# VectorE's own counter in the head loop replaced by drains, one behind each group of instructions

## The chip, the cores and the metric

The kernel runs on one core of one Trainium2 chip. The metric is device time in microseconds (us) of one execution. The kernel before takes 3127.12 us, the median of three runs (3123.65 to 3127.17).

## The reference, cut to what matters

A graph attention layer, a log-domain linear layer, a second graph attention layer and a product-key memory attention are applied in turn to 2048 rows of 128 numbers, each with a layer norm ahead and a sum onto the rows. The change touches the last one alone. Cut to it:

```
q = (x @ Wq) * DIM ** -0.5                          # per head, 8 heads
sim = per half p of 2: (x @ Wq_pk)[p] . pk_keys[p]  # 128 scores per half
scores, idx = top_k(sim, 16)                        # of each half
score = scores[0][:, None] + scores[1][None, :]     # 256 sums of pairs
final, pk_idx = top_k(score, 16); w = softmax(final)
ind = idx[0] + 128 * idx[1], at pk_idx, + head * 16384
k = sum_k w[k] * keys_table[ind[k]]                 # 16 rows gathered
v = sum_k w[k] * values_table[ind[k]]
out = softmax(causal(q @ k.T)) @ v @ Wo             # summed over the heads
```

## The kernel before, in words

The first part (about a tenth of the time: layer norms, both graph layers, the linear layer) is not touched. Then comes the head loop: 8 heads, each with 16 tiles of 128 rows, 128 steps in all. The first head and the last stand unrolled, the six between are one hardware loop.

Each engine has its own program in `with nc.Block()`, in an order written by hand; semaphores tie them together. In step t of a head:

- GpSimd (`gather`, L235 to L245) waits until the row numbers of a tile are ready (`rows_full`) and a slot of the ring is free (`slot_free`, ring of 4), and issues 16 indirect DMAs, one for each of the 16 rows that every one of the 128 partitions picks. Each has 128 rows of 1 KB (key and value side by side).
- VectorE (`step`) does two things interleaved. It finds the row numbers of tile t + 2 (`find_start` to `look_up_5`): the top 16 of each half, the 54 sums that can be among the best (`find_pairs`), their top 16 (`find_best`...), and then by comparing, multiplying and adding (`look_up_2`, `look_up_3`, `look_up_4`, each over 16 x 54 elements) the number of the row. And it adds up the 16 gathered rows of tile t with their weights (`sum_rows`, k = 0 to 15, into two accumulators by turns), 256 wide. Beside these it takes the row maximum of the scores of tile t - 1 (`score_max`), the weights of tile t + 1 (`weigh`) and the projected output of tile t - 2 (`add_out`), and puts the sum of the accumulators to the keys and values (`add_sums`).
- TensorE projects tile t + 3, turns and multiplies the probabilities of tile t - 1 (`values`), turns the keys of tile t (`turn_keys`) and makes its scores (`scores`, which grow with t). ScalarE copies PSUM and takes exponentials.

Results pass between engines through semaphores: `look_up_5` raises `rows_full`, the gathers raise `gathered`, `add_sums` raises `kv_full`, `score_max` raises `nmax_full`, the projection raises `proj_full`.

VectorE's own order: an instruction doesn't see the result of one just ahead of it by order alone. In the kernel before each instruction of VectorE adds one to a semaphore of its own, `dve_done`, and `c.one()` counts along as the program is built. An instruction that reads or overwrites an earlier result waits until `dve_done` has the number of that earlier one:

```
dve.wait_ge(dve_done, n1)
n3 = sum_rows(t, 3)
```

Mostly the awaited instruction is two or more back, so that the sums and the search hide each other's latency. At each end of a head the counter is set back.

Of the kernel before, what the change touches and what calls it, by code (L numbers as in the profile page):

```python
# [16 lines left out]
P = 128  # L17
# [20 lines left out]
RING = 4  # L38

# [21 lines left out]
def build(nc, x_d, adj_d, wg_d, watt_d, aatt_d, wffn_d, bffn_d, wgat_d, agat_d, wpkq_d, pkk_d, table_d, wo_d, out_d):  # L61
    with ExitStack() as ctx:
# [190 lines left out]
        def _(dve):  # L253
# [296 lines left out]

            def find_start(t):

                s = t % 2

                dve.wait_ge(sim_sb, 1)
                dve.sem_inc(sim_sb, -1)
                dve.sem_inc(bank0_free, 1)
                for p in range(2):
                    v.max(half[:, p, 0, 0:8], sim[:, s, p * NKEY:(p + 1) * NKEY]).then_inc(dve_done, c.one())

            def find_replace(t):
                s = t % 2
                for p in range(2):
                    one = sim[:, s, p * NKEY:(p + 1) * NKEY]
                    v.match_replace(simr[:, p, :], half[:, p, 0, 0:8], one, LOWEST).then_inc(dve_done, c.one())
                for p in range(2):
                    one = sim[:, s, p * NKEY:(p + 1) * NKEY]
                    v.max_index(pos[:, p, 0:8], half[:, p, 0, 0:8], one).then_inc(dve_done, c.one())

            def find_second(t):  # L570
                for p in range(2):
                    v.max(half[:, p, 0, 8:16], simr[:, p, :]).then_inc(dve_done, c.one())

            def find_index(t):
                for p in range(2):
                    v.max_index(pos[:, p, 8:16], half[:, p, 0, 8:16], simr[:, p, :]).then_inc(dve_done, c.one())

            def find_rows(t):
                v.tensor_copy(half[:, 0, 1, :], pos[:, 0, :]).then_inc(dve_done, c.one())
                v.tensor_scalar(half[:, 1, 1, :], pos[:, 1, :], float(NKEY), hoff[:, 0:1], ALU.mult, ALU.add).then_inc(dve_done, c.one())  # L580

            def find_pairs(t):

                at = 0
                for i0, n, w in STAIRS:
# [3 lines left out]
                    v.tensor_tensor(out, first, second, ALU.add).then_inc(dve_done, c.one())  # L589
                    at += n * w  # L590

            def find_best(t):
                v.max(best[:, t % 2, 0:8], cand[:, 0, :]).then_inc(dve_done, c.one())  # L593

            def find_best_replace(t):
                v.match_replace(candr[:, :], best[:, t % 2, 0:8], cand[:, 0, :], LOWEST).then_inc(dve_done, c.one())
                v.max_index(bpos[:, 0:8], best[:, t % 2, 0:8], cand[:, 0, :]).then_inc(dve_done, c.one())
                v.tensor_scalar(nbest[:, t % 2:t % 2 + 1], best[:, t % 2, 0:1], -1.0, None, ALU.mult).then_inc(dve_done, c.one())
# [4 lines left out]
            def find_best_index(t):  # L603
                v.max_index(bpos[:, 8:16], best[:, t % 2, 8:16], candr[:, :]).then_inc(dve_done, c.one())

            def look_up_1(t):
                v.tensor_copy(bposf[:, :], bpos[:, :]).then_inc(dve_done, c.one())

            def look_up_2(t):
                v.tensor_tensor(pick[:, :, :], bposf[:, :].unsqueeze(2).to_broadcast([P, TOPK, NCAND]),  # L610
                                     iota[:, :].unsqueeze(1).to_broadcast([P, TOPK, NCAND]), ALU.is_equal).then_inc(dve_done, c.one())

            def look_up_3(t):
                v.tensor_tensor(pick[:, :, :], pick[:, :, :],
                                     cand[:, 1, :].unsqueeze(1).to_broadcast([P, TOPK, NCAND]), ALU.mult).then_inc(dve_done, c.one())

            def look_up_4(t):
                v.tensor_reduce(rowf[:, :], pick[:, :, :], X, ALU.add).then_inc(dve_done, c.one())
# [4 lines left out]
            def weigh(t):  # L623
# [3 lines left out]
                v.reciprocal(wrec[:, t % 2:t % 2 + 1], wsum[:, t % 2:t % 2 + 1]).then_inc(dve_done, c.one())  # L627
                dve.wait_ge(dve_done, c.n)
                v.tensor_scalar(wgt[:, t % 4, :], wexp[:, t % 2, :], wrec[:, t % 2:t % 2 + 1], None, ALU.mult).then_inc(dve_done, c.one())

            def find_all(t):
                for f in (find_start, find_replace, find_second, find_index, find_rows, find_pairs, find_best,
                          find_best_replace):
                    f(t)
                    dve.wait_ge(dve_done, c.n)
                find_best_second(t)

                v.tensor_copy(bposf[:, 0:8], bpos[:, 0:8]).then_inc(dve_done, c.one())
                dve.wait_ge(dve_done, c.n)
                find_best_index(t)  # L640
                dve.wait_ge(dve_done, c.n)
                for f in (look_up_1, look_up_2, look_up_3, look_up_4):
                    f(t)
                    dve.wait_ge(dve_done, c.n)
                look_up_5(t)

            def sum_rows(t, k):
# [3 lines left out]
                if k < 2:  # L651
                    v.tensor_scalar(a, row, w, None, ALU.mult).then_inc(dve_done, c.one())  # L652
                else:
                    v.scalar_tensor_tensor(a, row, w, a, ALU.mult, ALU.add).then_inc(dve_done, c.one())  # L654
                return c.n
# [9 lines left out]
            def add_out(t):  # L665
# [3 lines left out]
                v.reciprocal(prec[:, t % 4:t % 4 + 1], psum_row[:, t % 4:t % 4 + 1]).then_inc(dve_done, c.one())  # L669
                dve.wait_ge(dve_done, c.n)  # L670
# [7 lines left out]

            def step(h, t, first, last):
                a = (t + 2) % T  # L680
                find = not (last and t >= T - 2)
                prev = not (first and t == 0)
                if t == T - 2 and find:
                    v.tensor_scalar(hoff[:, :], hoff[:, :], float(NKV), None, ALU.add).then_inc(dve_done, c.one())
                if find:
                    find_start(a)
                dve.wait_ge(dve_done, c.n)
# [11 lines left out]
                dve.wait_ge(dve_done, n1 - 2)  # L699
                if find:  # L700
                    find_second(a)
                dve.wait_ge(dve_done, n1 - 1)
                n2 = sum_rows(t, 2)
                dve.wait_ge(dve_done, n1)
                n3 = sum_rows(t, 3)
                if prev and (t - 1) % T < 8:
                    score_max((t - 1) % T)
                if find:
                    dve.wait_ge(dve_done, n2 - 1)
                    find_index(a)  # L710
                dve.wait_ge(dve_done, n2)
                n4 = sum_rows(t, 4)
                dve.wait_ge(dve_done, n3)
                n5 = sum_rows(t, 5)
                if prev and (t - 1) % T >= 8:
                    score_max((t - 1) % T)
                if find:
                    dve.wait_ge(dve_done, n4 - 1)
                    find_rows(a)
                dve.wait_ge(dve_done, n4)  # L720
                n6 = sum_rows(t, 6)
                dve.wait_ge(dve_done, n5)
                n7 = sum_rows(t, 7)
                if not (last and t >= T - 1):
                    weigh((t + 1) % T)
                if find:
                    dve.wait_ge(dve_done, n6 - 1)
                    find_pairs(a)
                dve.wait_ge(dve_done, n6)
                n8 = sum_rows(t, 8)  # L730
                dve.wait_ge(dve_done, n7)
# [530 lines left out]
```

## Time and profile before

| what | before |
|---|---|
| median of 3 runs | 3127.12 us |
| profiled execution, span from first to last instruction | 4087.1 us |
| VectorE busy | 2320.4 us |
| GpSimd busy | 2019.0 us |
| TensorE busy | 1677.6 us |
| ScalarE busy | 748.5 us |
| first gather to last gather | 399.4 to 4035.2 us |

The profiled execution has no time of its own outside its span in what is shown; the span is taken as its time. It is 960 us longer than the median of the runs, so times inside it have to be read with care: durations of single instructions and the order of events, rather than shares. In the tables a line such as L654 is a line of the kernel before; "idle before" is the time in which the engine did nothing ahead of that instruction, and the name behind the arrow is what ended it (a name with q is the engine's sequencer: a wait or a step of a semaphore).

### The profile page before, as it was taken

Reading aid. Unit: us, or ns where it says so; the run is one execution under the profiler, and the core shown is the slowest. Engines: PE = TensorE matmul, PEld = TensorE weight load, DVE = VectorE, ACT = ScalarE, POOL = GpSimd, SP = SyncE. Lnnn points to the kernel's source line nnn. Section 1 sums busy time; section 2 is a strip of 40 time slices with the busy share of each in tenths; the row PEclk is TensorE's granted clock in tenths of the full one; section 3 lists DMA queues with packets and bytes.
Section 4 is the critical chain, followed back from the end, with each engine's and each line's share of the span. In section 5 each row is a group of like instructions: output and inputs, shape, how many; then the busy total and the mean of one; then the engine's idle time right before and its main releaser. Section 6 shows DMA issues by size and latency. Waiting matters only on the chain. (4 is left out here: it accounts for less than half of the span.)

```text
span 4087.1 us, 30985 instructions
## 1 busy us (share of the span) xinstructions
PE 1677.6 (41%) x7360; PEld 1258.2 (31%) x7360; DVE 2320.4 (57%) x8139; ACT 748.5 (18%) x1761; POOL 2019.0 (49%) x2061
## 2 busy tenths in 40 slices
PE   4666233443344334343343434343334334343345
PEld 3656122332233223232222222232223223232224
DVE  5687555566555656466554665455545555456554
ACT  3656011121111111111111111110111111111112
POOL 0000665646555466546555465546545465545553
PEclk8878556675666556665666556665667556665567
DMA  3200222222222222222222222222222222222221
GB/s 104 78 1 9 85 81 74 84 58 81 76 77 74 65 81 80 73 59 84 77 72 78 65 81 76 73 66 82 72 68 69 65 81 77 83 59 78 73 80 52
DMA packets 107936, 291.19 MB, mean 71 GB/s; under 512 B 34080, under 2 KB 39712, under 8 KB 105760
## 3 DMA queue, kind: packets, MB, share of 16 engines
q0 software_dynamic: 98304, 268.57, 22.9%
q1 hardware_dynamic: 8496, 20.97, 1.5%
q14 instruction: 95, 0.78, 0.1%
q8 instruction: 33, 0.54, 0.1%
q10 hardware_dynamic: 1008, 0.33, 0.1%
HBM read 288.69 MB, written 1.05 MB: 71 GB/s over the span
## 5 line engine op out<-in xcount | busy, mean ns | idle before, releaser
L242 POOL DMA_INDIRECT ring<-table,rows x2048 | 2017.2, 985 | 2015.3 <-POOLq L240 1391.6
L654 DVE SCALAR_TENSOR_TENSOR acc<-ring,wgt,acc 128x256 f32<-128x256 f32 x1792 | 807.1, 474 | 37.1 <-DVE best L593 11.5
L1189 PE MATMUL ps<-pts,work 128*128 128x128 f32 x2176 | 459.8, 380 | 508.7 <-PEq L1187 256.9
L1189 PEld LDWEIGHTS ps<-pts,work 128*128 128x128 f32 x2176 | 412.2, 283 | 563.4 <-issue 561.7
L1161 PE MATMUL ps<-work,qT 128*128 128x512 f32 (+3 forms) x576 | 360.7, 774 | 121.6 <-issue 78.2
L1175 PE MATMUL ps<-ident,work 128*128 128x128 f32 x1088 | 240.9, 375 | 375.0 <-PEq L1170 170.9
L661 DVE TENSOR_REDUCE nmax<-ps 128x1 f32<-128x128 f32 (+15 forms) x128 | 164.9, 1288 | 305.7 <-DVEq L660 259.3
L1175 PEld LDWEIGHTS ps<-ident,work 128*128 128x128 f32 x1088 | 184.3, 196 | 436.7 <-issue 436.7
L971 ACT ACTIVATE pts<-ps 128x512 f32<-128x512 f32 (+2 forms) x320 | 167.0, 533 | 822.3 <-ACTq L970 635.5
L669 DVE RECIPROCAL prec<-psum_row 128x1 f32<-128x1 f32 x127 | 19.7, 155 | 500.1 <-DVEq L668 472.1
L1197 PE MATMUL ps<-wo,oT 128*128 128x128 f32 x256 | 85.4, 430 | 445.5 <-issue 213.3
L1147 PE MATMUL ps<-keyd,qpk 128*128 128x256 f32 x256 | 114.3, 538 | 369.7 <-PEq L1146 189.7
L652 DVE TENSOR_SCALAR acc<-ring,wgt 128x256 f32<-128x256 f32 x256 | 86.2, 377 | 286.1 <-DMA ring<-table,rows 277.2
L1161 PEld LDWEIGHTS ps<-work,qT 128*128 128x128 f32 x576 | 144.5, 274 | 287.9 <-issue 287.9
L1153 PE MATMUL ps<-ident,work 128*128 128x128 f32 x128 | 50.7, 396 | 388.7 <-PEq L1151 293.2
L1197 PEld LDWEIGHTS ps<-wo,oT 128*128 128x128 f32 x256 | 55.7, 271 | 474.2 <-issue 474.2
L945 ACT ACTIVATE qpk<-ps 128x128 f32<-128x128 f32 x128 | 35.5, 277 | 798.5 <-ACTq L944 571.2
L963 ACT ACTIVATE work<-ps,nmax 128x128 f32<-128x128 f32 (+15 forms) x128 | 149.0, 1164 | 136.6 <-ACTq L961 99.1
L1147 PEld LDWEIGHTS ps<-keyd,qpk 128*128 128x128 f32 x256 | 49.1, 240 | 395.3 <-issue 395.3
L1153 PEld LDWEIGHTS ps<-ident,work 128*128 128x128 f32 x128 | 23.5, 184 | 407.4 <-issue 407.3
L975 ACT ACTIVATE oT<-ps 128x128 f32<-128x128 f32 x128 | 35.5, 277 | 597.3 <-ACTq L974 527.3
L980 ACT ACTIVATE work<-ps 128x128 f32<-128x128 f32 x128 | 35.5, 277 | 596.4 <-ACTq L979 499.9
(196 smaller groups left out, 2997.4 us busy)
## 6 DMA issues: line engine op xcount, KB each, us to landing
ring<-table,rows POOLq DMA_INDIRECT x2048
staged<-adj_in SPq DMA_DIRECT2D x16, 1024.0 KB, 4.8
wpkq<-w_pkq SPq DMA_DIRECT2D x8, 128.0 KB
out<-xs SPq DMA_DIRECT2D x1, 832.0 KB, 4.4
keyd<-pk_keys SPq DMA_DIRECT2D x16, 32.0 KB
wo<-w_o SPq DMA_DIRECT2D x8, 64.0 KB
out<-xs SPq DMA_DIRECT2D x1, 192.0 KB, 2.1
watt<-w_att ACTq DMA_DIRECT2D x1, 64.0 KB, 5.6
```

The costliest lines, as they stand in the source:

```text
L242: nc.gpsimd.indirect_dma_start(ring[:, t % RING, k, :], None, table_d, bass.IndirectOffsetOnAxis(ap=rows[:, t % RING, k:k + 1], axis=0),). ...
L652: v.tensor_scalar(a, row, w, None, ALU.mult).then_inc(dve_done, c.one())
L654: v.scalar_tensor_tensor(a, row, w, a, ALU.mult, ALU.add).then_inc(dve_done, c.one())
L661: v.reduce_max(nmax[:, t % 2:t % 2 + 1], ps[:, 4:8, :].rearrange("p b n -> p (b n)")[:, 0:(t + 1) * P], X, negate=True).then_inc(nmax_full, 1)
L963: s.activation(prob[:, t % 2, 0:L], ps[:, 4:8, :].rearrange("p b n -> p (b n)")[:, 0:L], ACT.Exp, bias=nmax[:, t % 2:t % 2 + 1], accum_out ...
L971: s.activation(pts[:, (parity + b) % 2, 0:n * P], ps[:, 2 + (parity + b) % 2, 0:n * P], ACT.Copy).then_inc(pt_sb, 1)
L1147: m.matmul(ps[:, 0, 2 * P:4 * P], qpk[:, :], keyd[:, :], start=True, stop=True).then_inc(sim_full, 1)
L1153: m.transpose(ps[:, 2, 0:P], kv[:, t, 0:D], ident[:, :]).then_inc(kt_full, 1)
L1161: m.matmul(ps[:, 4 + at // 512, 0:w], qT[:, t % 8, :], kT[:, at:at + w], start=True, stop=True)
L1175: ins = m.transpose(ps[:, 2 + (parity + b) % 2, j % 4 * P:(j % 4 + 1) * P], prob[:, t % 2, j * P:(j + 1) * P], ident[:, :])
L1189: ins = m.matmul(ps[:, 1, 0:P], kv[:, j, D:2 * D], pts[:, (parity + b) % 2, j % 4 * P:(j % 4 + 1) * P], start=(j == 0), stop=(j == t))
L1197: m.matmul(ps[:, 1, P:2 * P], oT[:, :], wo[:, :], start=True, stop=True).then_inc(proj_full, 1)
```

## The change

The counter `dve_done` goes from the head loop, with each `then_inc` and each wait on it. In its place stands `settle()`, which is `v.drain()`: VectorE's sequencer goes on only when all instructions ahead have finished. The program of a step is put into groups, inside which nothing depends on anything else of the group, with one drain behind each. Sums come in pairs (`sum_pair`). Of a step that finds rows, 14 drains are issued. Four things are also moved: the reciprocal of `add_out` (`add_out_1`, with its wait for `proj_full`) stands ahead of the wait for the gathered rows; the reciprocal of `weigh` stands ahead of sums 6 and 7; all 16 sums end before `find_best_index`, and `slot_free` is raised there; `add_sums` stands ahead of `look_up_2` rather than behind `look_up_5`. The copy of the 16 positions to float is two copies of 8. `AHEAD` is 2, as the distance was before. Cut to its core:

```diff
+            def settle():
+                v.drain()
...
             def find_replace(t):
                 s = t % 2
                 for p in range(2):
                     one = sim[:, s, p * NKEY:(p + 1) * NKEY]
-                    v.match_replace(simr[:, p, :], half[:, p, 0, 0:8], one, LOWEST).then_inc(dve_done, c.one())
-                for p in range(2):
-                    one = sim[:, s, p * NKEY:(p + 1) * NKEY]
-                    v.max_index(pos[:, p, 0:8], half[:, p, 0, 0:8], one).then_inc(dve_done, c.one())
+                    v.match_replace(simr[:, p, :], half[:, p, 0, 0:8], one, LOWEST)
+                    v.max_index(pos[:, p, 0:8], half[:, p, 0, 0:8], one)
...
             def find_best_index(t):
-                v.max_index(bpos[:, 8:16], best[:, t % 2, 8:16], candr[:, :]).then_inc(dve_done, c.one())
+                v.tensor_copy(bposf[:, 0:8], bpos[:, 0:8])
+                v.max_index(bpos[:, 8:16], best[:, t % 2, 8:16], candr[:, :])
             def look_up_1(t):
-                v.tensor_copy(bposf[:, :], bpos[:, :]).then_inc(dve_done, c.one())
+                v.tensor_copy(bposf[:, 8:16], bpos[:, 8:16])
...
+            def sum_pair(t, k):
+                sum_rows(t, k)
+                sum_rows(t, k + 1)
+            def find_all(t):
+                find_start(t)
+                settle()
+                for f in (find_replace, find_second, find_index, find_rows, find_pairs, find_best, find_best_replace,
+                          find_best_second):
+                    f(t)
+                    v.drain()
+                for f in (find_best_index, look_up_1, look_up_2, look_up_3, look_up_4):
+                    f(t)
+                    settle()
+                look_up_5(t)
...
                 if find:
                     find_start(a)
-                dve.wait_ge(dve_done, c.n)
+                settle()
                 if find:
                     find_replace(a)
+                if out:
+                    add_out_1((t - 2) % T)
                 dve.wait_ge(gathered[t % RING], h * (16 * TOPK * (T // RING)) + 16 * TOPK * (t // RING + 1))
-                sum_rows(t, 0)
-                n1 = sum_rows(t, 1)
-                if not (first and t < 2):
-                    add_out((t - 2) % T)
+                sum_pair(t, 0)
+                settle()
+                if out:
+                    add_out_2((t - 2) % T)
...
                 if find:
                     find_second(a)
-                dve.wait_ge(dve_done, n1 - 1)
-                n2 = sum_rows(t, 2)
-                dve.wait_ge(dve_done, n1)
-                n3 = sum_rows(t, 3)
+                sum_pair(t, 2)
                 if prev and (t - 1) % T < 8:
                     score_max((t - 1) % T)
+                settle()
...
+                sum_pair(t, 12)
+                settle()
                 if find:
                     find_best_second(a)
+                sum_pair(t, 14)
+                settle()
+                dve.sem_inc(slot_free, 1)
                 if find:
                     find_best_index(a)
+                    settle()
                     look_up_1(a)
                 if t > 0:
                     add_sums(t)
+                if find:
+                    settle()
+                    look_up_2(a)
+                    settle()
+                    look_up_3(a)
+                    settle()
+                    look_up_4(a)
+                    settle()
+                    look_up_5(a)
```

## Rows read from the trace of the kernel before

**Rows 1.** The page: span and busy time by engine.
```profile
span 4087.1 us, 30985 instructions
PE 1677.6 (41%) x7360; PEld 1258.2 (31%) x7360; DVE 2320.4 (57%) x8139; ACT 748.5 (18%) x1761; POOL 2019.0 (49%) x2061
```

**Rows 2.** Waits of GpSimd, the longest: what waited for what, total us, times, longest.
```profile
POOL ring L242 <- POOLq L240: 1391.6, 64, 396.7
```

**Rows 3.** Waits of VectorE, the two longest in total.
```profile
DVE prec L669 <- DVEq L668: 472.1, 28, 25.9
DVE acc L652 <- DMA ring<-table,rows: 277.2, 56, 12.2
```

**Rows 4.** Timeline of TensorE: start us, us, engine, line, instruction, idle before.
```profile
1269.20 0.76 PE L1189 MATMUL ps<-pts,work 128*128 128x128 f32 x2 [15.84 <-issue]
```

**Rows 5.** Gathers: groups by line (busy us, mean ns), then line L242's min/median/max ns.
```profile
L242 POOL DMA_INDIRECT ring<-table,rows x2048 | 2017.2, 985 | 2015.3 <-POOLq L240 1391.6 <-issue 620.4 <-DVE rows L621 2.7
...
L242 POOL DMA_INDIRECT ring<-table,rows x2048: 940/946/1893, 399.4 to 4034.2; - x187
```

**Rows 6.** Timeline of GpSimd: first gather, three of one lot, the last.
```profile
399.38 1.10 POOL L242 DMA_INDIRECT ring<-table,rows  x1 [396.66 <-POOLq L240]
...
2029.20 0.94 POOL L242 DMA_INDIRECT ring<-table,rows  x1 [12.76 <-POOLq L240]
...
2040.86 1.52 POOL L242 DMA_INDIRECT ring<-table,rows  x1 [0.30 <-issue]
2042.68 1.06 POOL L242 DMA_INDIRECT ring<-table,rows  x1 [0.30 <-issue]
...
4034.21 0.94 POOL L242 DMA_INDIRECT ring<-table,rows  x1 [0.30 <-issue]
```

**Rows 7.** Line L242 in two stretches: stretch, us, GpSimd busy, clock, DMA share, GB/s.
```profile
2029.15:2050.05 20.90, 16.22 (x16) 0.80 0.34 95
2050.25:2070.05 19.80, 15.11 (x16) 0.59 0.37 106
```

**Rows 8.** Timeline of VectorE through one step and into the next.
```profile
2024.59 1.05 DVE L610 TENSOR_TENSOR pick<-bposf,iota 128x864 f32<-128x864 f32 x1
2025.56 0.48 DVE L654 SCALAR_TENSOR_TENSOR acc<-ring,wgt,acc 128x256 f32<-128x256 f32 x1
2025.95 1.05 DVE L614 TENSOR_TENSOR pick<-pick,cand 128x864 f32<-128x864 f32 x1
2027.04 1.05 DVE L618 TENSOR_REDUCE rowf<-pick 128x16 f32<-128x864 f32 x1
2028.12 0.17 DVE L621 CAST rows<-rowf 128x16 uint32<-128x16 f32 x1
2028.24 0.43 DVE L677 TENSOR_TENSOR work<-acc 128x256 f32<-128x256 f32 x1
...
2030.16 0.60 DVE L652 TENSOR_SCALAR acc<-ring,wgt 128x256 f32<-128x256 f32 x2
...
2044.04 0.21 DVE L621 CAST rows<-rowf 128x16 uint32<-128x16 f32 x1
...
2051.91 0.69 DVE L652 TENSOR_SCALAR acc<-ring,wgt 128x256 f32<-128x256 f32 x2 [5.74 <-DMA ring<-table,rows]
```

**Rows 9.** Groups by line, shapes apart: score_max at its widest, and one narrower.
```profile
L661 DVE TENSOR_REDUCE nmax<-ps 128x1 f32<-128x2048 f32 x8 | 18.3, 2292 | 29.8 <-DVEq L660 29.8
...
L661 DVE TENSOR_REDUCE nmax<-ps 128x1 f32<-128x1152 f32 x8 | 10.9, 1357 | 3.6 <-issue 2.6 <-PE ps L1165 0.8 <-DVEq L660 0.2
```

**Rows 10.** Timeline of VectorE: its last two instructions.
```profile
4084.05 0.16 DVE L806 RECIPROCAL prec<-psum_row 128x1 f32<-128x1 f32 x1 [11.46 <-DVEq L805]
4084.25 0.35 DVE L808 SCALAR_TENSOR_TENSOR xs<-ps,prec,xs 128x128 f32<-128x128 f32 x1
```

**Rows 11.** VectorE's sequencer, lines L62 and L805: min/median/max ns, first and last start.
```profile
L62 DVEq DRAIN  x1: 391/391/391, 4084.3 to 4084.3; - x1
...
L805 DVEq EVENT_SEMAPHORE  x1: 21/21/21, 4083.9 to 4083.9; - x1
```

More of the change, by code:

```diff
@@ L631, in find_all @@
[L631 to L645, printed above, removed]
+                v.reciprocal(wrec[:, t % 2:t % 2 + 1], wsum[:, t % 2:t % 2 + 1])
@@ L651, in sum_rows @@
                 if k < 2:
[L652 to L655, printed above, removed]
+                    return v.tensor_scalar(a, row, w, None, ALU.mult)
+                return v.scalar_tensor_tensor(a, row, w, a, ALU.mult, ALU.add)
             def score_max(t):
@@ L679, in step @@
             def step(h, t, first, last):
-                a = (t + 2) % T
-                find = not (last and t >= T - 2)
+                a = (t + AHEAD) % T
+                find = not (last and t >= T - AHEAD)
                 prev = not (first and t == 0)
-                if t == T - 2 and find:
-                    v.tensor_scalar(hoff[:, :], hoff[:, :], float(NKV), None, ALU.add).then_inc(dve_done, c.one())
+                out = not (first and t < 2)
+                weigh = not (last and t >= T - AHEAD + 1)
@@ L715, in step @@
                 if prev and (t - 1) % T >= 8:
                     score_max((t - 1) % T)
+                settle()
                 if find:
-                    dve.wait_ge(dve_done, n4 - 1)
                     find_rows(a)
[L720 to L725, printed above, removed]
+                if weigh:
+                    weigh_1((t + AHEAD - 1) % T)
@@ L782, in _ @@
             dve.sem_inc(bank1_free, 1)
-            find_all(0)
-            weigh(0)
-            find_all(1)
-            dve.wait_ge(dve_done, c.n)
-            dve.sem_inc(dve_done, -c.n)
-            c.n = 0
+            for t in range(AHEAD):
+                find_all(t)
+                if t < AHEAD - 1:
+                    weigh_1(t)
+                    v.drain()
+                    weigh_2(t)
             for t in range(T):
                 step(0, t, True, False)
-            dve.wait_ge(dve_done, c.n)
-            dve.sem_inc(dve_done, -c.n)
-            c.n = 0
             with dve.Fori(1, HEADS - 1) as h:
@@ L796, in _ @@
                     step(h, t, False, False)
-                dve.wait_ge(dve_done, c.n)
-                dve.sem_inc(dve_done, -c.n)
-                c.n = 0
             for t in range(T):
                 step(HEADS - 1, t, False, True)
-            add_out(T - 2)
+            add_out_1(T - 2)
+            v.drain()
+            add_out_2(T - 2)
             score_max(T - 1)
-            dve.wait_ge(proj_full, 1)
-            dve.sem_inc(proj_full, -1)
-            v.reciprocal(prec[:, 3:4], psum_row[:, 3:4]).then_inc(dve_done, c.one())
-            dve.wait_ge(dve_done, c.n)
+            add_out_1(T - 1)
+            v.drain()
             v.scalar_tensor_tensor(xs[:, T - 1, :], ps[:, 1, P:2 * P], prec[:, 3:4], xs[:, T - 1, :],
```

96 lines of the change are left out of this document (34 added, 62 removed).

## The prediction

> **What bounds the kernel now.** I read the page first, then the waits of GpSimd and of VectorE, then the gathers one by one beside VectorE's timeline. On the page no engine is busy for more than 57% of the span [rows 1], so the bound is a chain, and the chain that ended last says nothing (it holds VectorE's last two instructions only). The trouble is that the profiled execution took 4087 us and the timed ones 3127. What is missing from the timed ones? GpSimd's waits show it: 1391.6 us ahead of gathers in 64 places, of which 396.7 us are the wait for the first [rows 2]. The other 995 us lie in 63 places inside the head loop, about every second lot of 16 gathers. Taken away, 4087 - 995 = 3092 us are left, within 35 us of the median. In those places VectorE waits for TensorE's projection, 472.1 us in 28 places [rows 3], and TensorE for its part has long gaps that no wait explains, such as 15.84 us ahead of 1269.20, while a lot was being issued [rows 4]. I take these gaps for something that recording adds, and the timed executions for ones in which GpSimd issues lot behind lot. That is an inference, and a rival below drops it.
>
> The second way to the same picture: a gather takes 0.946 us in the median and 0.30 us pass to the next [rows 5, 6], so 16 take 20.0 us. Beside an idle VectorE a lot is 19.8 us and 0.25 us of gap; beside a working one it is 20.9 us, 21.1 from start to start [rows 7]. With 399.4 us ahead of the first gather and 52 us behind the last (4087.1 less 4035.2) [rows 1, 6], 128 lots of 20.0 give 3011 us and 128 of 21.1 give 3152 us. The median lies between; it wants (3127.1 - 451.3) / 128 = 20.9 us a lot. I can read what little launch adds out of no row, and leave it at nothing.
>
> So what has the change to beat? Two loops compete. GpSimd's own is 20.9 us a step. The other spans two steps: row numbers out at 2028.29, the lot starts 0.9 later at 2029.20, ends at 2050.05, its rows are used at 2051.91 (1.9 later), and the row numbers of the tile two on are out 14.1 us behind the start of the sums (2030.16 to 2044.25) [rows 6, 7, 8]. Together 0.9 + 20.9 + 1.9 + 14.1 = 37.8 us against 2 x 20.9 = 41.8. VectorE has 4.0 us to spare in two steps. Its own work, from one set of row numbers to the next, is 2044.04 - 2028.12 = 15.9 us against 20.9 [rows 8].
>
> **The change part by part.** *The counter goes.* An increment and a fused wait take no time of their own in the rows: L654 starts at 2025.56 while L610 runs until 2025.64, each with its wait and its increment [rows 8]. I count their removal at nothing; either end of a bound would be zero, since the engine had not stopped.
>
> *Drains come.* No drain of VectorE stands inside its work, so I bound one. With no stall the next instruction starts 0.08 us before the end of the last (the pair above). With a wait for the instruction just ahead it starts 0.04 us behind its end: L614 ends at 2027.00, L618 starts at 2027.04 [rows 8]. The drain at the program's end began about when L808 did, took 0.391 us, and so ended 0.04 to 0.14 us behind L808's end at 4084.60 [rows 10, 11]. Then the sequencer, which could not run ahead, must bring the next instruction: from the end of L805's semaphore step at 3.92 to L806's start at 4.05 (all plus 4080) are 0.08 to 0.18 us, the first start being printed to a tenth [rows 10, 11]. I take 0.05 + 0.09 = 0.14 us from end to start; the bounds are 0.04 (as cheap as a wait) and 0.32. Against overlapped work a drain costs 0.14 + 0.08 = 0.22 us, where a dependent wait stood only 0.10.
>
> Of the 14 drains 13 lie between the start of the sums and the row numbers. In that stretch five places had a dependent wait already (behind L669 and L627, ahead of L604, L618 and L621 by the code; the rows show L618 and L621): 13 x 0.22 - 5 x 0.12 = 2.3 us. *Moves.* `add_sums` comes inside the stretch (0.43 us) [rows 8], the reciprocal of `add_out` leaves it (0.16) [rows 10]; the split copy and the step of `slot_free`, behind a drain now and no longer hidden, add 0.1. Net 0.3 us, so the stretch goes from 14.1 to 16.7. The two-step loop becomes 37.8 + 2.6 = 40.4 us, still under 41.8. The row step had a score maximum of 1.36 us; the widest takes 2.29 [rows 9], which makes 41.3, 0.5 us short of the bound. VectorE's own step becomes 15.9 + 2.6 + 0.1 = 18.6, at most 19.5, under 20.9. GpSimd's issue covers all of it. By the bounds of a drain the stretch grows by 13 x 0.12 - 5 x 0.12 + 0.3 = 1.3 us or by 13 x 0.40 - 5 x 0.12 + 0.3 = 4.9, and the loop takes 39.1 to 42.7.
>
> *Waits moved ahead.* The wait for `proj_full` now stands before the gathered rows are waited for, and behind it on VectorE are sums 0 and 1 and all the rest. VectorE idles there anyway (5.74 us for the gather at 2051.91) [rows 8], so it costs nothing unless the projection comes over 5 us late. `slot_free` rises some 5 us earlier; with 4 slots nobody waits for it. `kv_full` rises 16.7 - 4.3 = 12.4 us behind the start of the sums (two products and a reduction of 1.05 us each, three drains and the last cast follow it), where it stood at 14.3. TensorE gets its keys 2 us earlier, which is worth nothing while gathers set the pace.
>
> *Off the loop.* Ahead of the first gather `find_all(0)` has 14 places that waited and now drain: 14 x 0.10 = 1.4 us, with nothing beside them. Behind the last gather the sums end later by some 1.3 us, but TensorE is still at tile 14 then; only the drains between reciprocal and sum of the last `add_out`s show, 2 x 0.10. With half of the hidden 1.3 I add 2 to 3 us in all: 3127 + 3 = 3130 us.
>
> *The price of gathers.* The gather at 2040.86 took 1.52 us and the next 1.06, beside L610 and L614, which read two tensors [rows 6, 8]. Mean less median over all gathers is 39 ns, 80 us in all [rows 5]. The longest, 1.893 us, is 0.947 over the median, under the 1.05 us of one such instruction [rows 5, 8]: it looks as if a gather waits out the instruction it meets, and no more. The change has the same instructions of that kind, with the same lengths, so I leave the price of a lot at 20.9.
>
> The Trainium skill speaks against any care about semaphores: its page "VectorE: DVE Perf Modes", section "The DRAIN you can't avoid", says that each operation starts only when the pipe is empty, and that leaving out increments saves nothing. The rows disagree with the first (0.08 us of overlap); with it a drain would cost 0.14 us rather than 0.22 and the loop would be 39.7, the forecast the same.
>
> **The rivals.** *Slower, the two-step loop takes over.* Mechanism: each drain empties engine and sequencer, and row numbers come late for the lot. It decides once the stretch grows by more than 4.0 us, that is at 0.33 us a drain, or at 3.1 us in the steps with the widest score maximum, where I have 2.6. For it: the upper bound of a drain is beyond that, and VectorE has other waits in the stretch (it waits for TensorE 28 times in the profile). Against it: the last drain ended close behind its instruction. With the loop 1 us over in half of the 64 pairs the time is 3130 + 32 = 3162; with 2 us over in all, 3258.
>
> *Faster, the gathers are held up less.* If VectorE holds GpSimd off for a whole run of two-tensor instructions (sum 14, L610, sum 15, L614, 2.8 us without a pause), drains break that run up. The two long gathers of the rows lost 0.57 + 0.11 = 0.68 us; half of that over 128 steps is 44 us: 3086. For it: the long gathers stand just there. Against it: the longest of 2048. The Trainium skill, "SBUF — State Buffer", section "SBUF: two separate sides", has an exclusive lock held for the whole instruction of VectorE with two SBUF inputs; by that rule a break between instructions frees nothing, and the trace's longest gather agrees.
>
> *Faster, TensorE's delay is real.* If a part of the waits of [rows 2] is in the timed runs too, keys that come 2 us earlier shorten it. The timed runs have at most 3127 - 3011 = 116 us over bare gathers; 2 us in a fifth of the steps are 50 us, 3080.
>
> *It does not do what it says* (drains as cheap as waits): nothing is lost, 3127.
>
> **How the numbers follow.** What a measurement of this kernel can tell from no change is about 0.2%, 6 us. Gathers go on setting the pace: 60%, predicted 3130 us, its own range 3115 to 3145, of which 0.37 falls within 0.2%, 0.15 above and 0.08 below by a shift of where gathers meet VectorE (0.05 us a lot is 6 us). Two-step loop: 20%, all slower. Gathers held up less 12%, TensorE's delay 8%, all faster. Sum: faster 0.28, same 0.37, slower 0.35. The range takes in the larger part of either side: 3092 to 3180.
>
> **What would show it.** In the trace after: an instruction behind a drain starts some 0.14 us behind the end of the one ahead (0.22 us later than overlapped); the stretch from the first sum to the row numbers is 16.5 to 17 us in a step with a score maximum of 1.36; a lot beside a working VectorE still 20.8 to 21.2; GpSimd, where no recording gap interferes, has 0.3 us ahead of each lot. I am wrong if a drain costs over 0.33 us, if lots beside VectorE change by over 0.1 us, or if the span changes through GpSimd's waits while the times follow it.

## The result, and the profile after

The changed kernel is slower: 3156.27 us, median of 4 runs (3150.90 to 3157.53), against 3126.29 for the kernel before (3123.65 to 3127.17). The ratio is 1.0097, with a 95% interval of 1.0083 to 1.0111: 30 us more, five times what can be told from no change. The profiled execution took 3156.09 us, its span 3154.2.

The page after, its counterpart to [rows 1]:

```profile
span 3154.2 us, 32777 instructions
PE 1582.3 (50%) x7360; PEld 1216.4 (39%) x7360; DVE 2418.2 (77%) x8265; ACT 758.2 (24%) x1761; POOL 2091.1 (66%) x2061
```

The gathers by line and by minimum, median and maximum (as [rows 5]), and then GpSimd's waits (as [rows 2]):

```profile
L243 POOL DMA_INDIRECT ring<-table,rows x2048 | 2089.2, 1020 | 1022.5 <-issue 623.3 <-POOLq L241 398.9 <-DVE rows L625 0.3
...
L243 POOL DMA_INDIRECT ring<-table,rows x2048: 942/947/1797, 401.6 to 3113.5; - x187
...
POOL ring L243 <- issue: 623.3, 2046, 0.3
POOL ring L243 <- POOLq L241: 398.9, 1, 398.9
```

After the one wait for the first row numbers GpSimd never waits again: 2046 pauses of 0.30 us each. So no drain delays a lot by coming late with row numbers; the lot itself got longer. The trace of before that the prediction used has 995 us of idle GpSimd, so a second trace of the unchanged kernel was taken (label b_same below; 3122.8 us for that execution). Its page, gathers and waits:

```profile
span 3120.9 us, 30985 instructions
...
L242 POOL DMA_INDIRECT ring<-table,rows x2048 | 2059.8, 1006 | 1019.8 <-issue 623.6 <-POOLq L240 396.1
...
L242 POOL DMA_INDIRECT ring<-table,rows x2048: 942/946/1844, 398.9 to 3081.4; - x187
...
POOL ring L242 <- issue: 623.6, 2047, 0.3
POOL ring L242 <- POOLq L240: 396.1, 1, 396.1
```

The two spans differ by 33.3 us. From the first gather's start to the last one's end are 3082.3 - 398.9 = 2683.4 us before and 3114.4 - 401.6 = 2712.8 after: 29.4 of the 33.3. Busy time of the gathers grew by 2089.2 - 2059.8 = 29.4 and the pauses between them not at all (623.6 and 623.3). The rest is 2.7 us ahead of the first gather and 1.2 behind the last. **The whole change is in the mean length of a gather, 1006 to 1020 ns, while the median stayed at 946.** Some gathers are held up, and after the change more of them, or longer.

Which ones? One step of VectorE in the trace after, and GpSimd in the same stretch:

```profile
1229.00 0.76 DVE L641 TENSOR_SCALAR acc<-ring,wgt 128x256 f32<-128x256 f32 x2 [3.23 <-DMA ring<-table,rows]
...
1231.27 0.95 DVE L648 TENSOR_REDUCE nmax<-ps 128x1 f32<-128x768 f32 x1
...
1235.62 0.87 DVE L642 SCALAR_TENSOR_TENSOR acc<-ring,wgt,acc 128x256 f32<-128x256 f32 x2
...
1240.66 0.42 DVE L665 TENSOR_TENSOR work<-acc 128x256 f32<-128x256 f32 x1
1241.16 1.06 DVE L614 TENSOR_TENSOR pick<-bposf,iota 128x864 f32<-128x864 f32 x1
1242.30 1.06 DVE L618 TENSOR_TENSOR pick<-pick,cand 128x864 f32<-128x864 f32 x1
1243.43 1.05 DVE L622 TENSOR_REDUCE rowf<-pick 128x16 f32<-128x864 f32 x1
1244.56 0.25 DVE L625 CAST rows<-rowf 128x16 uint32<-128x16 f32 x1
```

```profile
1236.22 1.08 POOL L243 DMA_INDIRECT ring<-table,rows  x1 [0.30 <-issue]
...
1240.11 0.95 POOL L243 DMA_INDIRECT ring<-table,rows  x1 [0.30 <-issue]
1241.36 1.68 POOL L243 DMA_INDIRECT ring<-table,rows  x1 [0.30 <-issue]
1243.35 0.95 POOL L243 DMA_INDIRECT ring<-table,rows  x1 [0.30 <-issue]
```

The gather at 1241.36 starts 0.20 us into L614, which ends at 1242.22, and ends at 1243.04: 0.82 us behind L614. The one at 1236.22 starts inside a sum that ends at 1236.49 and ends at 1237.30: 0.81 behind it. The one at 1240.11 starts 0.10 us behind the end of a sum, and the one at 1243.35 starts 0.01 us before L618 ends and then stands beside L622, which reads one tensor; both take 0.95. The first of them also shows that only its start counts: L665 reads two tensors and starts while it runs, and doesn't hold it. The rule that comes out of this: **a gather that starts inside a VectorE instruction reading two tensors from SBUF is put off to that instruction's end, and then takes about 0.81 us more.** As a free one takes 0.946, only what remains of the instruction beyond 0.14 us is lost. Very near the instruction's start the rule is not sharp: with one margin of 0.03 us there for all traces it gives the lengths of the gathers within 19 to 76 ns rms in twelve of the thirteen traces, with the margin and the 0.81 us fitted to each trace within 7 to 44; in the thirteenth (b_split4) it is off by over 170 ns rms either way.

The same step before:

```profile
1218.89 0.74 DVE L652 TENSOR_SCALAR acc<-ring,wgt 128x256 f32<-128x256 f32 x2 [5.68 <-DMA ring<-table,rows]
...
1221.18 0.95 DVE L661 TENSOR_REDUCE nmax<-ps 128x1 f32<-128x768 f32 x1
...
1228.96 1.05 DVE L610 TENSOR_TENSOR pick<-bposf,iota 128x864 f32<-128x864 f32 x1
1229.93 0.48 DVE L654 SCALAR_TENSOR_TENSOR acc<-ring,wgt,acc 128x256 f32<-128x256 f32 x1
1230.33 1.05 DVE L614 TENSOR_TENSOR pick<-pick,cand 128x864 f32<-128x864 f32 x1
...
1232.50 0.21 DVE L621 CAST rows<-rowf 128x16 uint32<-128x16 f32 x1
```

```profile
1228.99 1.84 POOL L242 DMA_INDIRECT ring<-table,rows  x1 [0.31 <-issue]
1231.14 1.06 POOL L242 DMA_INDIRECT ring<-table,rows  x1 [0.30 <-issue]
```

Here too gathers are held in the look-up: the one at 1228.99 starts 0.03 us into L610 and ends 0.82 us behind its end, the one at 1231.14 starts inside L614. So the question is only how much is lost in each place. Summed over all 2048 gathers, as what each takes beyond 0.945 us, with "look-up" those that start beside the instructions that write `pick`:

| kernel | median us (ratio) | span | lost by gathers | in the look-up | elsewhere, mostly sums |
|---|---|---|---|---|---|
| before (b_same) | 3126.29 | 3120.9 | 124.5 | 83.4 | 41.1 |
| after | 3156.27 (1.0097) | 3154.2 | 153.9 | 89.1 | 64.8 |

153.9 - 124.5 is the 29.4 us again. Why the phase moved (the moment of a gather's start within the VectorE instruction that it meets) is what the experiments ask. Two things tie the two engines together. The first sum waits for the last row, which is usable 1.83 us behind the lot's end, when the next lot's first gather is 1.53 us old. That alone would not fix the phase: from the first sum to L614 the 126 steps take anything from 11.1 to 13.8 us, two distances of gathers. But each hold sets the beat anew. A gather held by a sum ends 0.81 us behind that sum, the next one starts 0.30 later, and then one starts every 1.25 us while none is held. In the step shown the last sum that held a gather ends at 1236.49, so gathers start 1.12 us behind it (1237.61), and at 2.37, 3.62 and 4.87; L614 starts 4.67 us behind it, and the gather at 1241.36 falls 0.20 us inside. In 84 of the 126 steps of this trace a gather starts 0.2 us into L614.

### The profile page after: what moved, and what is told of

Same layout as the page of the kernel before. It is cut to its first block and busy times, and to the rows that moved or that the text cites. A ratio compares the mean times of both kernels' runs of the same rounds, so it can differ in the third digit from the quotient of the medians.

```text
span 3154.2 us, 32777 instructions
## 1 busy us (share of the span) xinstructions
PE 1582.3 (50%) x7360; PEld 1216.4 (39%) x7360; DVE 2418.2 (77%) x8265; ACT 758.2 (24%) x1761; POOL 2091.1 (66%) x2061
## 3 DMA queue, kind: packets, MB, share of 16 engines
q1 hardware_dynamic: 8496, 20.97, 1.9%
HBM read 288.69 MB, written 1.05 MB: 92 GB/s over the span
## 5 line engine op out<-in xcount | busy, mean ns | idle before, releaser
L243 POOL DMA_INDIRECT ring<-table,rows x2048 | 2089.2, 1020 | 1022.5 <-issue 623.3
L642 DVE SCALAR_TENSOR_TENSOR acc<-ring,wgt,acc 128x256 f32<-128x256 f32 x1792 | 775.5, 474 | 1.8 <-issue 1.0
L1169 PE MATMUL ps<-pts,work 128*128 128x128 f32 x2176 | 426.0, 363 | 33.8 <-PEq L1167 33.0
L1141 PE MATMUL ps<-work,qT 128*128 128x512 f32 (+3 forms) x576 | 294.3, 649 | 65.3 <-PEq L1138 65.3
L1141 PEld LDWEIGHTS ps<-work,qT 128*128 128x128 f32 x576 | 119.3, 228 | 187.8 <-issue 187.8
L648 DVE TENSOR_REDUCE nmax<-ps 128x1 f32<-128x128 f32 (+15 forms) x128 | 164.2, 1283 | 14.1 <-DVEq L647 14.1
L614 DVE TENSOR_TENSOR pick<-bposf,iota 128x864 f32<-128x864 f32 x128 | 135.6, 1060 | 11.9 <-issue 0.4
L618 DVE TENSOR_TENSOR pick<-pick,cand 128x864 f32<-128x864 f32 x128 | 135.5, 1058 | 12.0 <-issue 3.0
L622 DVE TENSOR_REDUCE rowf<-pick 128x16 f32<-128x864 f32 x128 | 134.7, 1052 | 9.4
L1068 PE MATMUL ps<-work 128*128 128x128 f32 x1024 | 137.4, 278 | 1.4 <-PEq L1065 0.7
L1068 PEld LDWEIGHTS ps<-work 128*128 128x128 f32 x1024 | 125.0, 193 | 6.9 <-issue 6.9
```

What stands on the lines that cost most here:

```text
L243: nc.gpsimd.indirect_dma_start(ring[:, t % RING, k, :], None, table_d, bass.IndirectOffsetOnAxis(ap=rows[:, t % RING, k:k + 1], axis=0),). ...
L618: v.tensor_tensor(pick[:, :, :], pick[:, :, :], cand[:, 1, :].unsqueeze(1).to_broadcast([P, TOPK, NCAND]), ALU.mult)
L642: return v.scalar_tensor_tensor(a, row, w, a, ALU.mult, ALU.add)
L648: v.reduce_max(nmax[:, t % 2:t % 2 + 1], ps[:, 4:8, :].rearrange("p b n -> p (b n)")[:, 0:(t + 1) * P], X, negate=True).then_inc(nmax_full, 1)
L1068: ins = m.matmul(ps[:, OUT_BANKS[t % 4], 0:D], ptg[:, n % 3, i * P:(i + 1) * P], hB[:, j, :], start=(j == 0), stop=(j == T - 1))
L1141: m.matmul(ps[:, 4 + at // 512, 0:w], qT[:, t % 8, :], kT[:, at:at + w], start=True, stop=True)
```

## The experiments

Names beginning with a_ are built on the kernel after, those with b_ on the kernel before. Ratios are to the kernel before, run on the same chip. Expectations stand as they were written.

**Drains or order: a_counter and b_drains.** The first keeps the new order and puts the counter back; the second keeps the old order and makes each wait on the counter a drain, 31 in a step.

```diff
 # a_counter: kernel after, and then_inc(dve_done, c.one()) on each of its instructions
             def settle():
-                v.drain()
+                dve.wait_ge(dve_done, c.n)
 # b_drains: kernel before, each instruction without its increment
-                dve.wait_ge(dve_done, n1 - 1)
+                v.drain()
```

> The order of the changed kernel, with the own counter back in place of its drains inside the steps (each group waits until all of VectorE's instructions so far are counted; the two searches ahead of the loop keep their drains). Theory M (a gather whose start falls on a running two-tensor instruction of VectorE is put off to that instruction's end, and the new order makes more such meetings; the drain itself is not what costs): by counting meetings over the changed kernel's records with every gap behind a group cut from 74 to 34 ns, 128 lots take 2674 to 2676 us against 2673 to 2679 for the changed kernel and 2644 for the kernel before, so the time stays within 8 us of 3156. Rival D (the drains cost the 30 us, each emptying engine and sequencer on the way to the row numbers): the time comes back to within 6 us of 3127.

> The order of the kernel before, with a drain in the place of every own wait of a step (31 a step instead of 14). A drain costs 0.074 us from end to start in the trace of the changed kernel, 0.155 against overlapped work, so the stretch from the first sum to the row numbers grows from 14.1 to about 18.3 us and the two-step loop to 0.9 + 21.0 + 1.9 + 18.3 = 42.1 us, just where two lots are (42.0). Theory M: GpSimd still waits for little (under 0.5 us a step), and the time moves by the meetings: counted over the records of before with 74 ns at each wait, 128 lots take 41 to 46 us more: 3165 to 3185, with some steps bound by the loop on top. Rival D (each drain costs about 30 us / (128 x 14) = 17 ns of the step): 128 x 31 x 0.017 = 67 us more, 3193. Rival O (the order alone is what costs): 3127 to 3133.

Measured: a_counter 3123.19 us, 0.9991 (0.9982 to 1.0000; 11 runs, 3114.5 to 3127.5, of which the profiled one was the fastest); b_drains 3228.42, 1.0327 (1.0313 to 1.0341). My figure for a_counter, which counted meetings beforehand, missed by 33 us, and the rival's (within 6 us of 3127) came true: taken alone, this run speaks for the rival, and only the runs below, with more work or without a drain, tell the two apart. The count had put the shift behind each group at 40 ns, while from the last sum that held a gather to the look-up there are 4.36 us in this trace and 4.67 in that of the kernel after (medians), which moves a gather's start from 0.5 us inside the look-up to 0.2. So the moves alone cost nothing in sum, and the drains bring the 33 us. In the profile of a_counter gathers lose 56.6 us in the look-up and 58.1 elsewhere. Taken as two steps: the new order moves 17 us of loss onto the sums and takes 27 off the look-up, 10 us less in all in these two profiles; the drains then bring back 32.5 in the look-up and 6.7 in the sums. b_drains came out above every figure written down (at most 3185 by Theory M, 3193 by Rival D), since in it the other bound shows as well. GpSimd's waits there:

```profile
POOL ring L242 <- issue: 635.9, 2017, 1.5
POOL ring L242 <- POOLq L240: 454.9, 30, 398.6
```

29 lots came late, by 56 us together, with a stretch from first sum to row numbers of 18.7 us in the median (20.7 at most); gathers lost 155.7 us, 31 more than before. With 12 us more in the short pauses that makes up the 100 us by which first gather to last gather grew (2783.5 against 2683.4).

**Is it what drains cost, or where they put the look-up? a_split4, b_split4, a_late256.** Two take the long instructions away: the comparison and the product over 16 x 54 are cut in four pieces each. The third gives VectorE more work: one idle reduction of 256 columns ahead of the look-up.

```diff
 # a_split4, b_split4: look_up_2, and look_up_3 in the same way
+                for k in range(0, TOPK, LOOK):      # LOOK = 4
+                    v.tensor_tensor(pick[:, k:k + LOOK, :], ..., ALU.is_equal)
 # a_late256: kernel after
                     settle()
+                    v.tensor_reduce(junk[:, :], aT[:, 0:256], X, ALU.add)
                     look_up_2(a)
```

> The changed kernel, with the two long two-tensor instructions of the look-up (16 x 54 elements, 1.06 us each) cut into four of 4 x 54 each; the output is the same. VectorE works some 0.6 us a step longer. Theory M: what a gather can lose falls from 0.9 to about 0.2 us at those instructions; counted over the records, 128 lots take 55 to 71 us less: 3085 to 3101. Rival L (the lock is held over a run of such instructions with no pause between them, however they are cut): no gain, 3150 to 3160. Rival W (VectorE's own work or the two-step loop is the bound): 0.6 us a step more for half or all of the steps, 3190 to 3230.

> The kernel before, with the same cut of the two look-up instructions into four each (sum 15 stays between them). Theory M: counted over the records of before, 128 lots take 41 to 45 us less: 3080 to 3086. Rival L: 3120 to 3130. Rival W: 3165 or more.

> The changed kernel, with one idle instruction of VectorE more ahead of look_up_2 (a maximum-like reduction of 256 numbers into a tile nobody reads, some 0.34 us): the look-up starts that much later in each step. Theory M (what counts is where a gather starts relative to the long two-tensor instructions): in the changed kernel 114 of 128 lots have a gather that starts early inside L614 and loses 0.67 us; moved by 0.34 us the loss becomes another one; counted over the records the time falls by 30 to 75 us, 3080 to 3126, though VectorE does more. Rival D (VectorE's time up to the row numbers is what costs): 0.34 us a step more, half or all of it in the time: 3178 to 3200. If neither holds the time stays at 3156.

Measured: a_split4 3096.91, 0.9901 (0.9886 to 0.9916); a_late256 3094.33, 0.9896 (0.9880 to 0.9913); b_split4 3173.81, 1.0146 (1.0130 to 1.0161), a plain miss: Rival W had 3165 or more, but its mechanism isn't there either, since GpSimd waits only 4.5 us for row numbers behind the first lot. **The kernel after with 0.42 us of useless work added to each step is 62 us faster.** If drains cost by their own length, more work on VectorE could not help. The look-up of a_late256, VectorE and then GpSimd:

```profile
1218.68 0.42 DVE L754 TENSOR_REDUCE junk<-aT 128x1 f32<-128x256 f32 x1
1219.01 1.05 DVE L615 TENSOR_TENSOR pick<-bposf,iota 128x864 f32<-128x864 f32 x1
1220.14 1.07 DVE L619 TENSOR_TENSOR pick<-pick,cand 128x864 f32<-128x864 f32 x1
```

```profile
1218.88 0.94 POOL L244 DMA_INDIRECT ring<-table,rows  x1 [0.30 <-issue]
1220.12 0.94 POOL L244 DMA_INDIRECT ring<-table,rows  x1 [0.30 <-issue]
1221.37 0.94 POOL L244 DMA_INDIRECT ring<-table,rows  x1 [0.30 <-issue]
```

Gathers start at 1218.88 and 1220.12, just before L615 and just before L619, and neither is held. Two instructions of 1.05 us, 1.13 apart, fit between gathers 1.25 apart; in this trace the look-up loses 15.6 us in all, not 89.1.

**The same effect without a drain: a_counter_late400.** The kernel a_counter, with an idle reduction of 400 columns at the same place, brings the look-up as late as in the kernel after.

```diff
+                    v.tensor_reduce(junk[:, :], aT[:, 0:400], X, ALU.add).then_inc(dve_done, c.one())
```

> The changed kernel's order with the counter (3123 us), and an idle reduction of 400 numbers ahead of look_up_2, which puts the look-up off by about 0.55 us: as much as the drains put it off (first sum to L614 takes 12.01 us in the median with the counter, 12.56 with drains). Theory M (the drains cost through the place where the look-up meets the gathers, not as drains): what lots lose beside the look-up rises from 0.44 to about the 0.70 us of the changed kernel, the time is 3145 to 3160. Rival D (the drains as such cost): 0.55 us of work changes nothing while GpSimd sets the pace, 3117 to 3129.

Measured 3159.44, 1.0116 (1.0100 to 1.0131): the time of the kernel after, without one drain in the steps, as Theory M had it. From the first sum to the look-up (medians), where the next gather's start falls behind the look-up's (in how many of 126 steps), what the look-up loses and the median time:

| kernel | look-up starts | a gather starts behind it | loses | median us |
|---|---|---|---|---|
| b_same | 10.51 | 0.03 (35), 0.35 (52), 0.7 (39) | 83.4 | 3126 |
| a_counter | 12.01 | 0.4 to 0.5 (98) | 56.6 | 3123.19 |
| a_counter_late400 | 12.49 | 0.0 (46), 1.2 (42) | 100.4 | 3159.44 |
| after | 12.56 | 0.2 (84) | 89.1 | 3156.27 |
| a_late256 | 12.96 | 1.1 (101) | 15.6 | 3094.33 |

Among the four kernels in the new order the median start moves by less than 1.25 us, the distance of two gathers, and the loss goes from 0.44 us a lot to 0.78 and down to 0.12. The third column says why: the sooner behind the start of an instruction of 1.05 us a gather comes, the more it loses. In a_late256 it comes at the end of the first one, mostly just ahead of the second, and is free; in 42 steps of a_counter_late400 it comes just behind the second one's start. The gathers' groups by line in a_counter, a_counter_late400 and a_late256 (busy us, mean ns, then idle):

```profile
L243 POOL DMA_INDIRECT ring<-table,rows x2048 | 2050.0, 1001 | 1021.8 <-issue 623.5 <-POOLq L241 398.3
```

```profile
L244 POOL DMA_INDIRECT ring<-table,rows x2048 | 2095.2, 1023 | 1019.8 <-issue 623.6 <-POOLq L242 396.2
```

```profile
L244 POOL DMA_INDIRECT ring<-table,rows x2048 | 2018.6, 986 | 1026.9 <-issue 615.9 <-POOLq L242 400.9 <-DVE rows L626 8.8
```

**The unchanged kernel again: b_same.** No edit. It asks whether the 995 us of the first trace are in the kernel or in its recording.

> The kernel before, unchanged, for a second look at its trace. Theory M: the 995 us of idle GpSimd in its first trace belong to that one recording; the span comes out within 1% of 3127, GpSimd has 0.3 us ahead of every gather, and what gathers lose to VectorE is some 0.9 to 1.0 us a lot (1.20 in the changed kernel, 0.90 with the counter in its order). Rival: the waits belong to this kernel whenever it is recorded (its order of increments and waits), and the span is near 4090 again.

Measured: span 3120.9, with the waits shown above, as Theory M had it; a single run.

**Does the cure hold elsewhere? a_counter_split4 and a_fused.** The pieces in the counter's version, and the kernel after with comparison and product in one instruction for each of the 16 rows:

```diff
 # a_fused: in place of look_up_2 and look_up_3
+                for k in range(TOPK):
+                    v.scalar_tensor_tensor(pick[:, k, :], iota[:, :], bposf[:, k:k + 1], cand[:, 1, :], ALU.is_equal, ALU.mult)
```

> The changed kernel's order with the counter, and the look-up instructions cut into four. Cutting won 59 us in the changed kernel and lost 47 in the kernel before, where a gather that started at the four pieces waited until the last one had ended (up to 1.1 us), though gathers elsewhere go on at the end of the instruction they meet. Theory R (the pieces are held together when each carries an increment and the sequencer runs ahead of them, as in the kernel before): the gathers beside them lose 0.7 to 1.1 us again, and the time is 3140 to 3175. Theory P (it was the place: there the pieces follow a sum directly, here they follow a wait on all earlier work): each piece lets go, the lots lose 0.5 to 0.7 us, and the time is 3065 to 3095, under both kernels.

> The changed kernel, with the comparison and the product of the look-up made in one instruction per picked row: 16 of 54 elements (some 0.21 us each, 0.13 from start to start) in place of two of 864; the output is the same. One drain less. Theory M: no instruction there is long, so a gather loses at most 0.1 us to it if each lets go: 3070 to 3100. If a run of such instructions holds a gather until its end (as the cut ones did in the kernel before): up to 1 us a lot more than now, 3160 to 3220.

Measured: a_counter_split4 3079.38, 0.9851 (0.9834 to 0.9867), look-up loss 15.8 us; a_fused 3095.20, 0.9898 (0.9882 to 0.9915), loss 13.1. Short instructions in the look-up lose little in either version of the new order, at each of the phases tried.

**Why not in b_split4? b_wait_split4 and b_late_split4.** There the first piece follows a sum with nothing between. VectorE and GpSimd in b_split4:

```profile
1800.51 0.48 DVE L657 SCALAR_TENSOR_TENSOR acc<-ring,wgt,acc 128x256 f32<-128x256 f32 x1
1800.91 1.26 DVE L612 TENSOR_TENSOR pick<-bposf,iota 128x216 f32<-128x216 f32 x4
...
1800.94 2.04 POOL L243 DMA_INDIRECT ring<-table,rows  x1 [0.30 <-issue]
```

The gather ends at 1802.98, 0.81 us behind the end of the fourth piece (1802.17): all four held it as if they were one. The first experiment widens the wait ahead of each four pieces to all earlier work; the second also moves sum 15 ahead of them.

```diff
 # b_wait_split4, b_late_split4: ahead of look_up_2 and of look_up_3
-                    dve.wait_ge(dve_done, n14 - 1)      # and n15 - 1
+                    dve.wait_ge(dve_done, c.n)
```

> The kernel before with the look-up cut into four, and with a wait for all earlier work ahead of each four (sum 15 stays between them). One thing differs from the cut kernel of 3174 us: the waits. Theory P (pieces hold a gather until the last of them when they follow a sum with no pause, and let go one by one when they follow a wait): the loss beside the look-up falls from 1.01 us a lot to 0.1 to 0.3, the time is 3060 to 3090. Rival N (the neighbouring sums matter, however they are waited for): the long meetings stay, 3145 to 3175.

> The kernel before with sums mostly one by one, but sums 14 and 15 ahead of the look-up, and the look-up cut into four behind a wait. Theory M with P: beside the sums lots lose the 0.32 us of the kernel before (0.51 in the changed kernel, where all sums stand in pairs), beside the look-up 0.12 to 0.2 as in the cut kernels behind a wait; 0.44 to 0.52 us a lot against 0.97 before, so 58 to 68 us less: 3059 to 3069, the fastest of all. If the sums' loss goes by place rather than by pairs: 3070 to 3085. If the pieces hold together again: over 3140.

Measured: b_wait_split4 3064.89, 0.9810 (0.9797 to 0.9824); b_late_split4 3055.60, 0.9782 (0.9768 to 0.9795), a little under its range. In b_wait_split4 a gather that starts in the pieces:

```profile
1232.51 1.26 DVE L612 TENSOR_TENSOR pick<-bposf,iota 128x216 f32<-128x216 f32 x4
...
1233.13 1.16 POOL L243 DMA_INDIRECT ring<-table,rows  x1 [0.30 <-issue]
```

Less 0.81 us, its end at 1234.29 puts the release at 1233.48, about 0.3 us ahead of the last piece's end. The two wider waits are worth 109 us against b_split4; look-up loss goes from 129.8 to 21.9 us. b_late_split4 is the fastest kernel of this study, 2.2% ahead of before and 3.2% of after; its gathers lose 12.5 us in the look-up and 41.5 elsewhere, and none takes over 1.28 us:

```profile
L243 POOL DMA_INDIRECT ring<-table,rows x2048: 942/947/1278, 399.7 to 3011.8; - x187
```

## Why the prediction was right in its range and wrong on the price of a lot

I forecast 3130 us, with slower at 0.35 and no change as the likeliest class. It became 3156, inside the stated range of 3092 to 3180 but outside the 3115 to 3145 of the case that I held likeliest. That the wide range took it in was luck: its upper part was there for the two-step loop, which did not take over.

**The bound: right.** GpSimd issues lot behind lot, in both kernels. The timed runs wanted 20.9 us a lot by my sum; b_same has 20.97 from start to start. That the first trace's idle time came with its recording is supported too, by one trace: b_same has none of it and runs at the timed speed.

**The term that was mis-sized: the price of a lot, "I leave the price of a lot at 20.9".** It went from 20.97 to 21.20 us, over the 0.1 us that I had named as proof of error. 0.23 x 128 = 29.4 us, practically the whole miss. I had the mechanism in the sentence before: a gather "waits out the instruction it meets, and no more". From "the same instructions of that kind, with the same lengths" I concluded that the price stays. But the price of a meeting is what remains of the instruction, from 0 to 0.9 us, and the phase decides it. I gave the phase 0.05 us a lot and a chance of 0.23; a_late256, a_counter and a_counter_late400 show 0.12 to 0.78 us in the look-up alone. And I had written down what moves it: sums by pairs, `add_sums` into the stretch, 2 us of drains.

**The drain: cheaper than taken.** 0.074 us from one instruction's end to the next one's start (L614 ends at 1242.22, L618 starts at 1242.30), 0.12 where `slot_free` is raised behind it; I took 0.14. Against overlapped work (-0.08, confirmed) it costs 0.15, not 0.22. The Trainium skill's page "VectorE: DVE Perf Modes", section "The DRAIN you can't avoid", says that the next operation does not start before the pipe is empty, and adds that one that isn't held starts earlier. I had taken only the first half and set my rows against it. L654 at 1229.93, 0.08 us before L610's end at 1230.01, is such an earlier start, so the trace fits the second half.

**The stretch: right in kind.** First sum to row numbers out: 16.26 us in the median, not 16.7, from 14.25 (forecast 14.1). In the steps with a score maximum of 1.36 us, for which I had named 16.5 to 17, it is 16.0 to 16.5, from 14.2: 1.9 us more where I had 2.6, as drains are cheaper. In the step shown, with the same score maximum of 0.95 us, 1218.89 to 1232.71 is 13.8 and 1229.00 to 1244.81 is 15.8. Row numbers are still 3.5 us ahead of their lot. VectorE's idle time ahead of the sums went from 5.68 to 3.23 us and nobody paid for it, as forecast; the moved waits cost nothing that shows either.

**Off the loop: not to be told.** The first gather starts 2.7 us later (I had 1.4), but a_late256, with the same drains there, starts it at 398.9, as b_same does. Behind the last gather it is 1.2 us more, where I had 0.85 (half of 1.3, and 0.2).

**The rivals.** *Two-step loop takes over* did not happen here: GpSimd never waits. Its arithmetic fits b_drains roughly: with that trace's own lot of 21.2 us (20.0 and 1.2 lost) 0.9 + 21.2 + 1.9 + 18.7 = 42.7 us passes 42.4, and 29 lots come late. *Gathers are held up less* named the right place, the run of sum 14, L610, sum 15, L614, and the wrong sign; b_wait_split4 shows that such a run can be broken up, with pieces and a wait rather than with drains around long instructions. *TensorE's delay is real* falls with b_same. *It does nothing* falls with the time.

The Trainium skill, "SBUF — State Buffer", section "SBUF: two separate sides", has VectorE hold the shared port pair for the whole of an instruction with two SBUF inputs, against GpSimd operations that read SBUF. The traces agree on which instructions hold a gather, and on the whole instruction. b_split4, where four instructions held one gather, goes beyond it. That this lock is what delays the gathers is an inference from the pattern; no run here shows the port.

**Open.** Why pieces directly behind a sum act as one, and those behind a wait or a drain don't. A version of b_split4 with an instruction of one input ahead of the pieces was not tried. That the phase explains the numbers of before and after rests on the five kernels of the table and on the rule's fit, not on a run that shifts the phase of the kernel before alone.

## What to carry to other kernels

Where one engine paces the loop and another's instructions hold it up, ask at which moment each of its operations falls inside those instructions: with a locked phase, 0.3 to 0.5 us of delay cost or gave back 1 to 2% of this kernel. Count from the last operation that was held, since it is the hold that sets the beat of those behind it. Here it was better to cut the instructions that hold it into pieces, with a wait ahead of them, than to tune the phase, which any later edit moves again. And take a second trace when the profiled execution is far longer than the timed ones.

## What the runs showed of the hardware that I had not expected

- Four VectorE instructions of about 0.35 us directly behind a sum held a gather until the last had ended (2.04 us for it); behind a wait, the same four let it go between them (1.16 us).
- A held gather sets the beat: it ends 0.81 us behind the instruction that held it, and those behind it follow at 1.12, 2.37, 3.62 us, so the same meeting comes back in most steps although the steps differ by 2.7 us.
- Useless work can pay: 0.42 us more on VectorE in each step, 62 us less in all.
- Of the unchanged kernel one trace has a span of 4087.1 us and another 3120.9, with busy times of the gathers 2% apart (2017.2 and 2059.8).
